# A DLRM tower on eight cores: table rows by predicated copies, x0 split before it is turned, and loads that wait for each other

## The chip, the cores and the metric

The kernel runs on the 8 cores of one Trainium2 chip. Cores 0 to 3 lie on one die (die 0), cores 4 to 7 on the other (die 1). Each core works on its own 128 of the 1024 batch rows and exchanges nothing with the others. The time is device microseconds of the slowest core.

A core has five engines that matter here: TensorE (PE, with its weight loads shown as PEld), VectorE (DVE), ScalarE (ACT), GpSimd (POOL), and SyncE (SP), which only issues transfers. All start each instruction in program order and wait on semaphores.

## What is computed

```python
# 39 embedding rows of 16 numbers for each of 1024 samples
e = stack([tbl_f[ids[:, f]] for f in range(39)], axis=1)        # [B, 39, 16]
# three layers; W of layer i is [128, 39, fields of Xi]
Xi = X0 = e
for W, b in ((W0, b0), (W1, b1), (W2, b2)):
    Xi = einsum('hjk,bjd,bkd->bhd', W, X0, Xi) + b
    res.append(Xi.sum(axis=2))                                  # [B, 128]
h = concat(res + [dense_ctx])                                   # [B, 400]
h = relu(h @ W_top1 + b_top1)
h = relu(h @ W_top2 + b_top2)
y = h @ W_top3
```

Of the 39 tables 17 have 1000 rows, 7 have 1250, and 15 have 12,500 or 125,000.

## The kernel before

**Rows of the small tables (the start).** The 24 small tables are loaded whole (`tab_a`, `tab_b`), cut into blocks: row id `r` lies on partition `r & 127` at place `r >> 7` of 8 (tables of 1000) or 10 (tables of 1250). PE spreads the ids over the partitions in six groups of four fields (L732), DVE and ACT turn each group into a one-hot matrix (L580 on DVE for the even groups, L447 and L450 on ACT for the odd ones), and a matmul (L751, `look_up`) fetches all 8 or 10 places of each field into PSUM. DVE then multiplies them by a 0/1 mask of the place (L592, `pick_rows`) and adds the places up (L601, `keep_rows`) into `emb`. There are eight groups of fields, one PSUM bank each. The 15 large tables are gathered by 15 indirect transfers that POOL issues (L379) one after another.

**x0.** ACT copies `emb` to a second half of its free axis (L480, L483), so that PE's 16 transposes (L767) turn it out twice, on partitions 0 to 63 and 64 to 127. The lower copy is rounded to fp32r (the high part), the upper copy has the rounded value subtracted (the low part): L486, L489, L490, L491 on ACT, L626, L628, L656 on DVE, L400 on POOL, in pieces of 16, 32 and 80 samples. `xs` holds both parts, and every later use of x0 is one matmul against the 0/1 matrix `sel`, which adds them.

**Layer 0 and layer 1.** Layer 0 multiplies shifted copies of x0 (L775 on PE, L639 on DVE) and contracts them with `w0_sb` (L792) in five chunks of samples. The first chunk is a chain of its own; the others are woven into layer 1. Layer 1 (`layer1`, L815, L820, L823) runs over 16 groups of 8 samples and ten PSUM banks for each: three fp32r matmuls a bank, with weights `w1_hi` and `w1_lo` that ACT rounds (L462) and DVE and POOL subtract (L618, L390) after `w1` has landed. The results are scaled and added by ACT, DVE and POOL. PE starts layer 1 when `w1_hi` is complete and x1 of the first chunk is there.

**The end.** The last contraction with `w2_sb` (L928) and three small dense layers.

**Loads.** SP issues all of them at once: ids, three pieces of tables, `w0a`, `w0b`, two halves of `w1`, biases, and the five weights of the top layers. Only `w2`, which takes the place of the tables, waits for the last look-up. ACT issues `eye` and `consts`.

Of the kernel before, what the change touches and what calls it, by code (L numbers as in the profile page):

```python
# [21 lines left out]
BT = B // CORES  # L22
# [9 lines left out]
FIELDS_A = [f for f in range(F) if ROWS_OF[f] == RA]  # L32
FIELDS_B = [f for f in range(F) if ROWS_OF[f] == RB]
# [25 lines left out]
RP = 64  # L59
# [8 lines left out]
FIRST_BS, SECOND_BS = SB * CHUNKS[0][1], SB * CHUNKS[1][1]  # L68
REST_COLS = COLS - SECOND_BS * D
# [99 lines left out]

def build(nc, a, y_out):  # L170
# [9 lines left out]
    with ctx:  # L180
# [20 lines left out]
        pick_a = sb("pick_a", [BT, NA, VA])  # L201
        pick_b = sb("pick_b", [BT, NB, VB])
        picked = sb("picked", [BT, 2, N])

        emb = sb("emb", [BT, 2 * RP, D])


        xs = sb("xs", [128, COLS], fp32r)
        x0_exact = sb("x0_exact", [128, REST_COLS])

        sel = sb("sel", [128, 1 + NT0, P0], fp32r)
# [51 lines left out]
        bc_banks = (z3_ps, mlp_ps)  # L263

        turned = y_ps[:, 0:TURN, :].rearrange("k y (d b) -> k (y d) b", b=BT)
        xs_db = xs[:, :].rearrange("k (b d) -> k d b", d=D)
        exact_db = x0_exact[:, :].rearrange("k (b d) -> k d b", d=D)
# [6 lines left out]
        blk_banks = (y_ps[:, 0, :], y_ps[:, 1, :], y_ps[:, 2, :], y_ps[:, 3, :], x1_ps[:, :], g_ps[:, :])  # L274
# [18 lines left out]
        w1_loaded = [sem(f"w1_loaded{k}") for k in range(2)]  # L293
# [3 lines left out]
        pad_cleared = sem("pad_cleared")  # L297
# [7 lines left out]
        pick_taken = sem("pick_taken")  # L305
        small_kept = sem("small_kept")
        gathered = [sem(f"gathered{k}") for k in range(2)]
        emb_doubled = sem("emb_doubled")
        sel_made = sem("sel_made")
        x0_turned = sem("x0_turned")  # L310
        x0_hi_made = sem("x0_hi_made")
        x0_upper_made = sem("x0_upper_made")
        x0_lo_made = sem("x0_lo_made")
        x0_exact_kept = sem("x0_exact_kept")
        x0_rest_made = sem("x0_rest_made")
# [37 lines left out]
        def _(sp):  # L353
# [5 lines left out]
            sp.dma_start(w0a_sb[:, :, :], a["w0a"]).then_inc(w0_loaded, 16)  # L359
            sp.dma_start(w0b_sb[:, :, :], a["w0b"]).then_inc(w0_loaded, 16)  # L360
            for k, cols in enumerate((slice(0, NBANK // 2 * N), slice(NBANK // 2 * N, F * H))):
                sp.dma_start(w1_sb[:, cols], a["w1"][:, cols]).then_inc(w1_loaded[k], 16)
# [656 lines left out]
```

## Time and profile before

| | us |
|---|---|
| median of three runs (lowest to highest) | 227.25 (226.75 to 227.37) |
| time of the profiled execution | 226.71 |
| its span, slowest core (7) | 224.9 |
| spans of die 0 (cores 0 to 3) | 218.0 to 219.8 |
| spans of die 1 (cores 4 to 7) | 223.8 to 224.9 |
| PE busy, share of the span | 88% |

The span runs from the first instruction to the last on one core; 1.8 us lie around it in the profiled execution (226.71 less 224.9). The page shows the slowest core. Every core's trace can be asked, and two cores that run the same program can be held against each other.

### The profile page before, as it was taken

The numbers are of one execution on the slowest core, as the hardware profiler recorded it, in microseconds if no ns is written. First come the engines' busy times: TensorE is split into PE (matmuls) and PEld (weight loads), VectorE is DVE, ScalarE is ACT, GpSimd is POOL, SyncE is SP. The second block draws the span as 40 slices with busy tenths as digits, with TensorE's granted clock in tenths as the row PEclk, the third lists the DMA queues.
The fourth block names the chain that finished last, engine by engine and source line by source line (L and its number), as shares of the span: only waits on it lengthen the run. The fifth ranks groups of instructions, "written<-read, shape, count | busy, mean of one in ns | idle before, by whom it ended". The sixth has DMA issues, their size and how long they took to land.

```text
span 224.9 us, 3049 instructions; the slowest of 8 cores (218.0 to 224.9 us)
## 1 busy us (share of the span) xinstructions
PE 197.8 (88%) x908; PEld 152.7 (68%) x908; DVE 135.4 (60%) x417; ACT 117.2 (52%) x365; POOL 141.6 (63%) x147
## 2 busy tenths in 40 slices
PE   8560394879999999999999999999999999999996
PEld 7560384656667767677777777766766675887994
DVE  2400599638666656576775667677667668787001
ACT  2220581574547756666776656666364444875002
POOL 4878157034475976797797978877756666785000
PEclk9885587999999999999999999999999999999999
DMA  6999519100000000000000000000000000000000
GB/s 134 271 301 323 170 62 320 78 0 3 3 0 0 0 1 0 3 1 0 0 1 3 0 0 0 1 0 0 3 0 1 1 1 0 3 0 0 3 0 0
DMA packets 2838, 9.50 MB, mean 42 GB/s; under 512 B 1035, under 2 KB 1548, under 8 KB 2438
## 3 DMA queue, kind: packets, MB, share of 16 engines
q1 hardware_dynamic: 2054, 9.08, 13.2%
q0 software_dynamic: 480, 0.12, 0.4%
q8 instruction: 7, 0.11, 0.2%
q10 hardware_dynamic: 288, 0.11, 0.2%
q14 instruction: 9, 0.07, 0.1%
HBM read 9.31 MB, written 0.00 MB: 41 GB/s over the span
## 4 chain that ended last, share of the span: by engine, by line
PE 70%; DVE 10%; ACT 8%; another core or an unknown queue 6%; issue 4%; ACTq 0%; DVEq 0%
PE y_ps L823 13%; PE y_ps L815 13%; PE y_ps L820 13%; PE x_ps L792 10%; PE g_ps L832 5%; PE y_ps L928 4%; DVE acc L684 3%; PE g_ps L775 3%; ACT scaled L507 3%; DVE emb L601 3%; PE y_ps L722 2%; DVE products L639 2%; PE y_ps L767 2%; ACT x_exact L491 1%
## 5 line engine op out<-in xcount | busy, mean ns | idle before, releaser
L507 ACT ACTIVATE scaled<-y_ps,x_t 128x128 f32<-128x128 f32 x296 | 84.8, 371 | 59.8 <-PE y_ps L823 59.4
L684 DVE SCALAR_TENSOR_TENSOR acc<-y_ps,x_t,acc 128x128 f32<-128x128 f32 x296 | 83.8, 343 | 29.7 <-PE y_ps L823 29.7
L419 POOL TENSOR_TENSOR scaled<-scaled 128x512 f32<-128x512 f32 x58 | 74.5, 1285 | 36.2 <-ACT scaled L507 34.2
L815 PE MATMUL y_ps<-w_hi,x_hi 128*128 128x512 f32 (+1 forms) x160 | 71.5, 447 | 0.4 <-ACT x_hi L497 0.4
L823 PE MATMUL y_ps<-w_hi,x_lo 128*128 128x512 f32 (+1 forms) x160 | 62.6, 392 | 0.1
L820 PE MATMUL y_ps<-w_lo,x_hi 128*128 128x512 f32 (+1 forms) x160 | 62.3, 390 | 0.0
L815 PEld LDWEIGHTS y_ps<-w_hi,x_hi 128*128 128x128 f32 x160 | 30.1, 188 | 11.2 <-issue 2.2
L820 PEld LDWEIGHTS y_ps<-w_lo,x_hi 128*128 128x128 f32 x160 | 30.1, 188 | 9.3 <-issue 3.8
L823 PEld LDWEIGHTS y_ps<-w_hi,x_lo 128*128 128x128 f32 x160 | 30.0, 188 | 7.6 <-DVE x_lo L644 1.3
L792 PE MATMUL x_ps<-products,w_sb 117*128 117x512 f32 (+1 forms) x70 | 29.4, 513 | 0.7 <-DVE products L639 0.2
L379 POOL DMA_INDIRECT emb<-in_tbl,ids_sb x15 | 14.3, 956 | 6.3 <-issue 3.8
L639 DVE TENSOR_TENSOR products<-l_left,g_ps 117x512 f32<-117x512 f32 (+1 forms) x28 | 16.6, 592 | 0.2 <-PE g_ps L775 0.2
L775 PE MATMUL g_ps<-xs,sel 128*117 128x512 f32 (+1 forms) x33 | 14.1, 428 | 3.0 <-DVE xs L656 1.6
L792 PEld LDWEIGHTS x_ps<-products,w_sb 117*128 117x128 f32 x70 | 12.8, 190 | 5.3 <-DVE products L639 1.7
L679 DVE SCALAR_TENSOR_TENSOR acc<-y_ps,x_t,b_rows 128x128 f32<-128x128 f32 x16 | 5.6, 347 | 15.7 <-PE y_ps L823 12.2
L832 PE MATMUL g_ps<-diag,x 128*128 128x320 f32 x32 | 11.8, 452 | 1.7 <-DVE products L639 1.0
L423 POOL TENSOR_TENSOR scaled<-scaled 128x256 f32<-128x256 f32 x16 | 11.7, 734 | 1.3
L447 ACT ACTIVATE scaled<-y_ps,consts 128x512 f32<-128x512 f32 x3 | 2.1, 687 | 19.1 <-remote 9.8
L429 POOL TENSOR_TENSOR scaled<-scaled,acc 128x256 f32<-128x256 f32 x15 | 11.1, 738 | 1.2
L592 DVE TENSOR_TENSOR picked<-y_ps,pick_a 128x512 f32<-128x512 f32 x4 | 2.8, 692 | 14.9 <-remote 14.0
L411 POOL TENSOR_TENSOR diag<-x_t,consts 128x312 f32<-128x312 f32 x15 | 11.5, 769 | 0.1
L775 PEld LDWEIGHTS g_ps<-xs,sel 128*117 128x117 f32 x33 | 5.9, 178 | 7.9 <-issue 3.6
(104 smaller groups left out, 186.8 us busy)
## 6 DMA issues: line engine op xcount, KB each, us to landing
w_sb<-in_w SPq DMA_DIRECT2D x1, 2496.0 KB
g_sb<-in_w SPq DMA_DIRECT2D x1, 1280.0 KB
g_sb<-in_w SPq DMA_DIRECT2D x1, 1216.0 KB
wt_sb<-in_wt SPq DMA_DIRECT2D x1, 768.0 KB
w_sb<-in_tables SPq DMA_DIRECT2D x1, 576.0 KB
w_sb<-in_tables SPq DMA_DIRECT2D x1, 560.0 KB
w_sb<-in_tables SPq DMA_DIRECT2D x1, 512.0 KB
wt_sb<-in_wt SPq DMA_DIRECT2D x1, 512.0 KB
```

The costliest lines, as they stand in the source:

```text
L379: pool.indirect_dma_start(out=emb[:, n, :], out_offset=None, in_=a[f"tbl_{ORDER[n]}"], in_offset=bass.IndirectOffsetOnAxis(ap=ids_sb[:, n: ...
L419: nc.gpsimd.tensor_tensor(total, total, scaled[:, k, n, :], ALU.add).then_inc(pool_step, 1)
L423: nc.gpsimd.tensor_tensor(total[:, 0:2 * H], total[:, 0:2 * H], total[:, 2 * H:], ALU.add).then_inc(pool_step, 1)
L507: end = nc.scalar.activation(scaled[:, g % 2, i, m * H:(m + 1) * H], y_ps[:, (NBANK * g + n) % YRING, m * H:(m + 1) * H], ACT.Copy, scale= ...
L639: nc.vector.tensor_tensor(products[:, t, 0:w], l0_left[:, q % 2, 0:w], spread_bank(q, t)[0:P0, 0:w], ALU.mult).then_inc(products_made, 1)
L684: nc.vector.scalar_tensor_tensor(into, y, x, into, ALU.mult, ALU.add).then_inc(stepped, 1)
L775: mm(spread_bank(q, t)[0:P0, 0:w], sel[:, 1 + t, :], xs[:, at:at + w], start=True, stop=True).then_inc(spread_made, 1)
L792: mm(x1_ps[:, 0:WIDTH[q]], w0_sb[:, t, :], products[:, t, 0:WIDTH[q]], start=t == 0, stop=t == NT0 - 1).then_inc(products_used, 1)
L815: mm(out, hi, w1_hi[:, cols], start=True, stop=False)
L820: mm(out, hi, w1_lo[:, cols], start=False, stop=False)
L823: mm(out, lo, w1_hi[:, cols], start=False, stop=True).then_inc(y_made, 1)
L832: mm(g_ps[:, 0:FS * SB], x2[:, g % 2, :], diag[:, g % 2, :, :].rearrange("c j b -> c (j b)"), start=True, stop=True).then_inc(g_made, 1)
```

## The change

- **Tables.** One of the 17 tables of 1000 rows is stored like the tables of 1250, so there are 16 fields of 8 places and 8 of 10. Their look-ups fill whole banks (`LOOKS`): banks 0 to 3, then 4 and 5, and last bank 0 again.
- **Picking rows.** The masks are integers. For each place there is one `copy_predicated` from PSUM into `emb`: eight for the first 16 fields (256 elements a partition each), ten for the next 6 fields (96), ten for the last 2 (32). Each waits for the one ahead of it.
- **The split.** `emb_x` holds the rounded part in columns 0 to 38 and the rest in 39 to 77, made while the samples are on the partitions. Sixteen matmuls against a rounded unit matrix turn it to 78 partitions. ACT copies the lower eight of the 16 numbers out of PSUM and DVE the upper eight, in the three pieces of samples; `x0_exact` and POOL's subtraction are gone.
- **Order on ACT.** Rounding `emb` stands ahead of rounding `w1`, and its second part ahead of the last two banks of `w1`.
- **Loads.** SP waits between them: biases after the first table piece, `w0a` after the second, `w0b` after the third, `w1` in four pieces with about two transfers outstanding. The top layers' weights wait for `x1_hi_made`, and `w2` follows in three pieces. ACT issues `consts` ahead of `eye`.

```diff
-GROUPS = [(f, min(f + GA, NA), VA) for f in range(0, NA, GA)] + \
-         [(f, min(f + GB, NS), VB) for f in range(NA, NS, GB)]
+LOOKS = [(y, f, f + GA, VA) for y, f in zip(range(4), range(0, NA, GA))] + \
+        [(y, f, min(f + GB, NS), VB) for y, f in zip((4, 5, 0), range(NA, NS, GB))]
+PICKS = ((0, 4, 0, NA, VA), (4, 6, NA, NA + 2 * GB, VB), (0, 1, NA + 2 * GB, NS, VB))
+LOOKS_BEFORE = (4, 6, 7)
+W1_PIECES = ((0, 3), (3, 5), (5, 8), (8, 10))
+W2_PIECES = 3
...
+            sp.wait_ge(tab_a_loaded[0], 16)
             sp.dma_start(bias[:, 0:3 + C1 + C2], a["bias"]).then_inc(bias_loaded, 16)
...
+            sp.wait_ge(tab_a_loaded[1], 16)
+            sp.dma_start(w0a_sb[:, :, :], a["w0a"]).then_inc(w0_loaded, 16)
+            sp.wait_ge(tab_b_loaded, 16)
+            sp.dma_start(w0b_sb[:, :, :], a["w0b"]).then_inc(w0_loaded, 16)
+            for k, (n0, n1) in enumerate(W1_PIECES):
+                cols = slice(n0 * N, min(n1 * N, F * H))
+                if k == 1:
+                    sp.wait_ge(w0_loaded, 32)
+                elif k > 1:
+                    sp.wait_ge(w1_loaded[k - 2], 16)
+                sp.dma_start(w1_sb[:, cols], a["w1"][:, cols]).then_inc(w1_loaded[k], 16)
+            sp.wait_ge(x1_hi_made, 1)
...
+            act.wait_ge(place_copied, VA + 2 * VB)
+            nc.scalar.activation(emb_x[:, 0:NS, :], emb[:, 0:NS, :], ACT.Copy).then_inc(emb_hi_made, 1)
+            for k, (n0, n1) in enumerate(W1_PIECES):
+                if k == len(W1_PIECES) - 1:
+                    act.wait_ge(gathered[0], 16 * (LAST_GATHERS - NS))
+                    nc.scalar.activation(emb_x[:, NS:LAST_GATHERS, :], emb[:, NS:LAST_GATHERS, :], ACT.Copy).then_inc(emb_hi_made, 1)
+                act.wait_ge(w1_loaded[k], 16)
...
-                nc.vector.tensor_tensor(picked[:, i % 2, 0:n * v * D].rearrange("b (p d) -> b p d", d=D),
...
+                for p in range(v):
+                    if p > 0:
+                        dve.wait_ge(place_copied, sum(w for *_, w in PICKS[:i]) + p)
+                    nc.vector.copy_predicated(into, masks[:, :, :, p].unsqueeze(3).broadcast_to([BT, ys, fs, D]), rows[:, :, :, p, :]
+                                              ).then_inc(place_copied, 1)
...
+            for i in range(len(LOOKS)):
+                if i == len(LOOKS) - 1:
+                    warm(WARM[1], x1_ps)
...
-                end = nc.tensor.transpose(y_ps[:, d // DY, (d % DY) * BT:(d % DY + 1) * BT], emb[:, :, d], eye[:, :])
+                end = mm(y_ps[0:RX, d // DY, (d % DY) * BT:(d % DY + 1) * BT], emb_x[:, :, d], eye_r[:, :], start=True, stop=True)
```

**Order, first place: DVE from the picking of rows to x0.** Before, the multiplies and sums alternate (`picked` is the scratch between them, `emb` the result, `w_lo` the low part of `w1`):

```order
L592 TENSOR_TENSOR picked<-y_ps,pick_a 128x512 [waits looked_up,small_kept]
L601 TENSOR_REDUCE emb<-picked 128x64 [waits pick_taken]
L592 TENSOR_TENSOR picked<-x_ps,pick_a 128x128 [waits looked_up,small_kept]
L601 TENSOR_REDUCE emb<-picked 128x64 [waits pick_taken]
L592 TENSOR_TENSOR picked<-g_ps,pick_b 128x480 [waits looked_up,small_kept]
L601 TENSOR_REDUCE emb<-picked 128x16 [waits pick_taken]
L618 TENSOR_TENSOR w_lo<-g_sb,w_hi 128x512 [waits w1_hi_made] x5
L626 CAST xs<-y_ps 64x16x16 [waits x0_turned]
L628 TENSOR_TENSOR xs<-y_ps,xs 64x16x16 [waits x0_upper_made]
```

With the change, at the same place:

```order
L611 COPY_PREDICATED emb<-pick_a,y_ps 128x256 [waits place_copied] x7
L611 COPY_PREDICATED emb<-pick_b,y_ps 128x96 [waits looked_up]
L611 COPY_PREDICATED emb<-pick_b,y_ps 128x96 [waits place_copied] x9
L611 COPY_PREDICATED emb<-pick_b,y_ps 128x32 [waits looked_up]
L611 COPY_PREDICATED emb<-pick_b,y_ps 128x32 [waits place_copied] x9
L622 TENSOR_TENSOR emb_x<-emb,emb_x 128x384 [waits emb_hi_made]
L629 TENSOR_TENSOR w_lo<-g_sb,w_hi 128x512 [waits w1_hi_made] x5
L622 TENSOR_TENSOR emb_x<-emb,emb_x 128x192 [waits emb_hi_made]
L633 CAST emb_x<-emb 128x48 [waits gathered1]
L635 TENSOR_TENSOR emb_x<-emb,emb_x 128x48 [waits emb_last_hi_made]
L644 CAST xs<-y_ps 78x8x16 [waits x0_turned]
L644 CAST xs<-y_ps 78x8x32
```

The subtractions that made the low part of x0 moved from behind the turn to ahead of it, two of them behind the five steps of `w_lo`.

**Second place: ACT from `sel` to the first copies of x0.** Before:

```order
L462 ACTIVATE w_hi<-g_sb 128x512 [waits w1_loaded0]
L462 ACTIVATE w_hi<-g_sb 128x512 x4
L462 ACTIVATE w_hi<-g_sb 128x512 [waits w1_loaded1]
L462 ACTIVATE w_hi<-g_sb 128x512 x3
L462 ACTIVATE w_hi<-g_sb 128x384
L480 ACTIVATE emb<-emb 128x384 [waits small_kept]
L483 ACTIVATE emb<-emb 128x192 [waits gathered0]
L483 ACTIVATE emb<-emb 128x48 [waits gathered1]
L486 ACTIVATE xs<-y_ps 64x16x16 [waits x0_turned]
```

With the change:

```order
L471 ACTIVATE eye_r<-eye 128x128 [waits eye_loaded]
L473 ACTIVATE emb_x<-emb 128x384 [waits place_copied]
L482 ACTIVATE w_hi<-g_sb 128x512 [waits w1_loaded0]
L482 ACTIVATE w_hi<-g_sb 128x512 x2
L482 ACTIVATE w_hi<-g_sb 128x512 [waits w1_loaded1]
L482 ACTIVATE w_hi<-g_sb 128x512 [waits w1_loaded2]
L478 ACTIVATE emb_x<-emb 128x192 [waits gathered0]
L482 ACTIVATE w_hi<-g_sb 128x512 [waits w1_loaded3]
L482 ACTIVATE w_hi<-g_sb 128x384
L502 ACTIVATE xs<-y_ps 78x8x16 [waits x0_turned]
```

All ten roundings of `w1` moved behind the last predicated copy.

**Third place: SP, whose queue issues the loads.** Before, up to `w2` (`w_sb<-in_w`):

```order
L359 DMA w0a_sb<-in_w0a 117x896
L360 DMA w0b_sb<-in_w0b 117x896
L362 DMA g_sb<-in_w 128x2560
L362 DMA g_sb<-in_w 128x2432
L363 DMA bias<-in_bias 128x9
L367 DMA wt_sb<-in_wt 128x1536
L369 DMA w_sb<-in_w 128x4992 [waits looked_up]
```

With the change (`g_sb` is where `w1` lands):

```order
L363 DMA bias<-in_bias 128x9 [waits tab_a_loaded0]
L366 DMA w0a_sb<-in_w0a 117x896 [waits tab_a_loaded1]
L368 DMA w0b_sb<-in_w0b 117x896 [waits tab_b_loaded]
L376 DMA g_sb<-in_w 128x1536
L376 DMA g_sb<-in_w 128x1024 [waits w0_loaded]
L376 DMA g_sb<-in_w 128x1536 [waits w1_loaded0]
L376 DMA g_sb<-in_w 128x896 [waits w1_loaded1]
L381 DMA wt_sb<-in_wt 128x1536 [waits x1_hi_made]
L386 DMA w_sb<-in_w 128x1664 [waits late_loaded,looked_up]
```

Each load but the tables and the first piece of `w1` now stands behind a wait for an earlier one.

## Rows read from the trace of the kernel before

**Rows 1.** The page of core 7: head, and DMA share in 40 slices of 5.62 us.
```profile
span 224.9 us, 3049 instructions; the slowest of 8 cores (218.0 to 224.9 us)
...
DMA  6999519100000000000000000000000000000000
```
**Rows 2.** All cores: span and mean granted clock.
```profile
core 0: 219.4 us, clock 0.961
core 1: 219.8 us, clock 0.961
...
core 7: 224.9 us, clock 0.954
```
**Rows 3.** Core 7 by stretches of 5 us: start:end, busy us by engine, then clock.
```profile
core 7: us, PE busy (x) PEld busy (x) DVE busy (x) ACT busy (x) POOL busy (x), PEclk, DMA share, GB/s
...
20.00:25.00 5.00, 0.00 (x0) 0.00 (x0) 0.00 (x0) 0.00 (x0) 3.02 (x2) 0.50 0.83 239
...
35.00:40.00 5.00, 3.00 (x14) 3.00 (x15) 4.85 (x9) 0.91 (x3) 2.97 (x4) 0.70 0.96 323
```
**Rows 4.** Core 0 by the same stretches.
```profile
20.00:25.00 5.00, 0.00 (x0) 0.00 (x0) 4.93 (x9) 2.95 (x6) 3.68 (x3) 0.71 0.91 243
```
**Rows 5.** Core 7, chain that ended last: start, us, what.
```profile
11.05 13.94 another core or an unknown queue
...
34.81 1.21 DVE emb L601 x2
...
36.04 0.52 ACT emb L480
...
37.00 3.62 PE y_ps L767 x16
```
**Rows 6.** Core 7, timeline of ACT: start, us, instruction, idle before.
```profile
25.23 0.69 ACT L447 ACTIVATE scaled<-y_ps,consts 128x512 f32<-128x512 f32 x1 [9.76 <-remote]
...
27.56 5.19 ACT L462 ACTIVATE w_hi<-g_sb 128x512 fp32r<-128x512 f32 x10
...
45.94 2.33 ACT L491 ACTIVATE x_exact<-y_ps 64x1280 f32<-64x1280 f32 x1
```
**Rows 7.** Core 7, timeline of PE, from the first spread of x0 to layer 1.
```profile
42.01 0.35 PE L775 MATMUL g_ps<-xs,sel 128*117 128x256 f32 x1 [0.52 <-DVE xs L628]
...
46.43 1.54 PE L792 MATMUL x_ps<-products,w_sb 117*128 117x256 f32 x6
49.55 0.47 PE L775 MATMUL g_ps<-xs,sel 128*117 128x512 f32 x1 [1.57 <-DVE xs L656]
...
50.32 0.40 PE L815 MATMUL y_ps<-w_hi,x_hi 128*128 128x512 f32 x1
```
**Rows 8.** Core 0, timeline of PE: the fourth group of look-ups.
```profile
13.90 1.11 PE L751 MATMUL y_ps<-w_sb,scaled 128*128 128x128 f32 x8
```
**Rows 9.** Core 0, chain that ended last: the last gather.
```profile
20.94 10.20 DMA emb<-in_tbl,ids_sb
```
**Rows 10.** Core 0, transfers: KB, us from issue to landing.
```profile
g_sb<-in_w SPq DMA_DIRECT2D x1, 1216.0 KB, 19.3
...
emb<-in_tbl,ids_sb POOLq DMA_INDIRECT x15, 7.7
```
**Rows 11.** Core 7, DVE groups by shape, 0 to 50 us: count, busy, mean ns.
```profile
L592 DVE TENSOR_TENSOR picked<-y_ps,pick_a 128x512 f32<-128x512 f32 x4 | 2.8, 692 | 14.9 <-remote 14.0 <-PE y_ps L751 0.9
...
L639 DVE TENSOR_TENSOR products<-l_left,g_ps 117x256 f32<-117x256 f32 x2 | 0.8, 411 | 0.0
...
L592 DVE TENSOR_TENSOR picked<-x_ps,pick_a 128x128 f32<-128x128 f32 x1 | 0.3, 291 | 0.0
...
L621 DVE TENSOR_SCALAR bias<-bias 128x1 f32<-128x1 f32 x1 | 0.1, 139 | 0.0
```
**Rows 12.** Core 0, ACT groups by shape, 0 to 50 us.
```profile
L483 ACT ACTIVATE emb<-emb 128x192 f32<-128x192 f32 x1 | 0.3, 348 | 0.0
```
**Rows 13.** Core 4, timeline of PE: the transposes.
```profile
34.65 2.07 PE L767 MATMUL y_ps<-eye,emb 128*128 128x128 f32 x16 [1.70 <-ACT emb L483]
```

More of the change, by code:

```diff
@@ L31 @@
 RA, RB = 1000, 1250
-FIELDS_A = [f for f in range(F) if ROWS_OF[f] == RA]
-FIELDS_B = [f for f in range(F) if ROWS_OF[f] == RB]
+IN_A = 16
+FIELDS_A = [f for f in range(F) if ROWS_OF[f] == RA][:IN_A]
+FIELDS_B = [f for f in range(F) if ROWS_OF[f] == RA][IN_A:] + [f for f in range(F) if ROWS_OF[f] == RB]
 BIG = [f for f in range(F) if ROWS_OF[f] > RB]
@@ L200, in build @@
         place_of = sb("place_of", [BT, NS], i32)
[L201 to L211, printed above, removed]
+        pick_a = sb("pick_a", [BT, NA, VA], i32)
+        pick_b = sb("pick_b", [BT, NB, VB], i32)
+        emb = sb("emb", [BT, F, D])
+        emb_x = sb("emb_x", [BT, RX, D], fp32r)
+        eye_r = sb("eye_r", [128, 128], fp32r)
+        xs = sb("xs", [RX, COLS], fp32r)
+        sel = sb("sel", [RX, 1 + NT0, P0], fp32r)
         x0_t = sb("x0_t", [128, NT, F])
@@ L292, in build @@
         w0_loaded = sem("w0_loaded")
-        w1_loaded = [sem(f"w1_loaded{k}") for k in range(2)]
+        w1_loaded = [sem(f"w1_loaded{k}") for k in range(len(W1_PIECES))]
         bias_loaded = sem("bias_loaded")
@@ L559, in _ @@
             nc.vector.memset(h1[:, 0, :], 0.0).then_inc(warm_made, 1)
-            for at in (0, RP):
-                nc.vector.memset(emb[:, at + F:at + RP, :], 0.0).then_inc(pad_cleared, 1)
             dve.wait_ge(ids_loaded, 16)
@@ L597, in keep_rows @@
[L597 to L602 removed]
+                y0, y1, f0, f1, v = PICKS[i]
+                pick, at = (pick_a, f0) if v == VA else (pick_b, f0 - NA)
+                ys, fs = y1 - y0, (f1 - f0) // (y1 - y0)
@@ L604, in _, with make_emb_lo @@
             dve.wait_ge(picks_made, 2)
-            for n in range(SPREAD_AHEAD):
+            for n in range(N_BC):
                 make_one_hot(n)
-            for i in range(len(GROUPS)):
+            for i in range(len(PICKS)):
                 pick_rows(i)
-                if SPREAD_AHEAD + i < N_BC:
-                    make_one_hot(SPREAD_AHEAD + i)
-                if i > 0:
-                    keep_rows(i - 1)
-            keep_rows(len(GROUPS) - 1)
+            def make_emb_lo(f0, f1, k):
+                dve.wait_ge(emb_hi_made, k)
+                nc.vector.tensor_tensor(emb_x[:, F + f0:F + f1, :], emb[:, f0:f1, :], emb_x[:, f0:f1, :].bitcast(fp32), ALU.subtract).then_inc(emb_lo_made, 1)
@@ L756, in _ @@
                 spread_blocks(n)
-            for i in range(len(GROUPS)):
+            for i in range(len(LOOKS)):
+                if i == len(LOOKS) - 1:
+                    warm(WARM[1], x1_ps)
                 look_up(i)
```

152 lines of the change are left out of this document (68 added, 84 removed).

## Prediction

> **What bounds the kernel now.** I read the page's head first, then the spans of all cores, then the same stretches on a core of each die, then the chain of waits up to layer 1, and last the engines one by one around it. The head and the spans [rows 1, 2] say that the time is made on die 1: core 7 ends at 224.9 us, cores 0 and 1 at 219.4 and 219.8. The program is the same, so the question is where 5.5 us part. Layer 1 begins on core 7 at 50.32 [rows 7], and 224.9 - 50.32 = 174.6 us follow. On core 0 the same 174.6 would put layer 1 at 44.8. So the dies differ ahead of layer 1 only, and the change touches nothing behind it but the time of the late loads. All that I have to find is the start of layer 1, which I call L: span = L + 174.6, and time = span + 1.8 by the profiled execution.
>
> On core 7 the chain stands at 11.05 for 13.94 us on "another core or an unknown queue" [rows 5], and ACT too stands for 9.76 us until 25.23 [rows 6]. From 20 to 25 us DVE, ACT and PE of core 7 did nothing, while DVE of core 0 was busy for 4.93 us [rows 3, 4]. No row names what DVE and ACT waited for; PE shows nothing in that stretch either, so it was no work of PE's. What holds for both dies is a DMA share of 0.83 and 0.91. I call this the stall. After it DVE picks until 36.0, ACT doubles, PE turns x0 from 37.00 for 3.62 [rows 5], the first spread is at 42.01, and layer 1 follows 8.31 later [rows 7].
>
> On core 0, with no stall, something else ends last: the final gather, issued at 20.94, which takes 10.20 us [rows 9], while the gathers' median is 7.7 [rows 10].
>
> **Does the spacing end the stall?** For it: the stall falls in the stretch in which all loads but `w2` are issued and most unfinished, and not in that of `w2`: from 35 to 40 us core 7 moves 323 GB/s at a share of 0.96 and DVE is busy for 4.85 of 5 us [rows 3]. One transfer at full rate does not stop DVE; what is different earlier is how many transfers are pending at once. With the change, beside the gathers, three (the tables) and later two are. Against it: core 0 had the same queue and no stall, and the gathers remain. I take it that the stall goes, at 6 in 10, and work out L from core 0.
>
> The Trainium skill says in "SBUF — State Buffer", under "Who interferes with whom", that DMA never contends with a compute engine; by that rule the stall has another cause and the spacing leaves it. That is the third case below. The `w2` stretch agrees with the rule, the idle stretch does not yet contradict it.
>
> **The sum, without a stall.** (1) The four look-ups of the 16 fields end on core 0 at 13.90 + 1.11 = 15.0 [rows 8]. `eye` now lands behind `consts`, and its cast and the spreads of ids follow: I add 0.5. 15.5.
>
> (2) The copies. The trace has no predicated copy. The nearest are products from PSUM: 411 ns for 256 elements, 291 for 128, and 139 for one element [rows 11]. On that line 96 elements take 253 and 32 take 176; a step that waits for the one ahead of it adds about 0.02. So 8 x 0.43 + 10 x 0.27 + 10 x 0.20 = 8.1 us. Bounds: if the waits hid in the pipeline, some 1.5 less; if the engine took two cycles for an element, the increment of 120 ns for 128 elements [rows 11] counts once more, 8 x 0.24 + 10 x 0.09 + 10 x 0.03 = 3.1 more. I take 8.1, by the nearest rows; before, picking took from 25.0 to 36.0 with a one-hot in it, so this part gains about 2. It ends at 23.6. The twelve warming matmuls and the last look-up lie under the 96-element copies.
>
> (3) ACT rounds `emb` in 0.52 [rows 5] and only then `w1`: 24.2, and eight banks at 0.52 (ten took 5.19 [rows 6]) give 28.3. Before, these ran under the picking, for nothing; this is what the new order costs, 4.2 us on the path. Then the rounding of the gathered rows, 0.35 [rows 12]: 28.7. DVE is through five `w_lo` steps by then and needs three short steps, about 0.7: 29.4. POOL's part of `w_lo` starts earlier than on core 7 before and is wanted only at the sixth bank.
>
> Do the loads keep up? Before, the second half of `w1` landed 19.3 after its issue, at about 24.5 [rows 10]. The bytes ahead of it are the same; the waits of SP add a landing and an issue here and there, hidden by the transfer that is still running. I expect 25 to 26.5 for the last piece, which ACT wants at 28.7. The Trainium skill advises in "DMA: Bandwidth & Descriptors", "Rules for kernel authors", to issue a DMA early and wait on it late; by that, spacing can only cost, here at most the lateness beyond 28.7. The last gathers, issued at 20.94, meet only `w1` and no top-layer weights, so I expect them by 27, within the median of 7.7 [rows 10].
>
> (4) Turning x0. 16 transposes took 3.62 on core 7 and 2.07 on core 4 [rows 5, 13]; core 7's mean granted clock from 35 to 40 us was 0.70 [rows 3], so part of its 3.62 ran at the lower level of 1.2 GHz. The new ones are 78 columns of fp32r weights instead of 128 of fp32. Between 2.0 and 3.6 I take 3.0, as PE idles ahead of them: 32.4.
>
> (5) The copies out of PSUM. Before, a cast, a subtraction that waits for it, and the hand-over take 42.01 - 40.62 = 1.4; now ACT has its half earlier and DVE needs one step of 128 elements: 0.6. First spread at 33.0. (6) From the first spread to the last step of layer 0 the rows give 46.43 + 1.54 - 42.01 = 5.96. Before, PE then waited for DVE's subtraction, itself behind ACT's 2.33 us for `x_exact` [rows 6, 7]. That goes: all three pieces are copied by 128, 256 and 640 elements a partition, under the layer 0 chain, in gaps. What is late next is ACT's x1, about 0.5, with the three spreads under it, so 6.75 instead of 8.31. L = 39.8.
>
> (7) Span 214.4, time 216.2; core 1 was 0.4 above core 0 [rows 2]; and the median of the runs is 0.5 above the profiled execution. That makes **217.0**, 4.5% under 227.25.
>
> **What is costed at nothing.** POOL's subtraction of the last piece is off the chain and its removal gives nothing. The five top-layer loads and the three of `w2` now run beside layer 1, from about 40 to 60 us, and are wanted after 200; if they stopped DVE or ACT as in the stall, each us of it beyond the slack of layer 1 would come back.
>
> **The rivals.** *The stall is shortened or moves, or the gathers stay late.* If the last gather lands at 31.1 as before [rows 9], the turn starts at 31.6 and the time is 219.2. If DVE and ACT of die 1 come free at 19 to 20 instead of 25, some 4 to 5 us are added: 221.5. This gives 218.8 to 224. Chance 0.18.
>
> *The stall stays until 25.* Look-ups are done; one one-hot of 0.75 and 8.1 of copies end at 34.2, then ACT's 0.52 + 4.2 + 0.35, 0.7, 3.0, 0.6 and 6.75 give L = 50.4, against 50.32. The gains of (2), (5) and (6) are eaten by (3). Time 226.8 to 227.3: no change. The idle rows of die 1 speak for it, as nothing in them names a transfer. Chance 0.12.
>
> *Slower: the order on ACT.* With the stall in place, the 28 copies must take less than 8.2 us or the roundings behind them arrive later than before. At two cycles an element they take 11.2 and the time is 230. Without the stall the same 3.1 give 220, still faster. Chance of slower 0.10.
>
> **How the numbers follow.** The forecast has 0.60. Its own range is 213.5 (copies 1.5 shorter, turning 1.0 shorter, one us of the rest) to 218.8. The range should leave out 2 in 10: it reaches over the shortened stall and half of the case of no change, 213 to 227. A change of 0.3%, 0.7 us, is about what a measurement of this kernel can tell. Faster: 0.60 + 0.18 + a little of the third case = 0.79; within: 0.11; slower: 0.10.
>
> **What would show it.** Right: the cores of both dies within 1.5 us of each other; DVE on die 1 without idle time over 2 us between 11 and 25; predicated copies of 0.43, 0.27 and 0.20 us; layer 1 at about 40; no wait of PE for `xs` between layer 0's last step of the first chunk and layer 1. Wrong: an idle stretch on die 1 that ends near 25 as before (third case), ACT waiting for pieces of `w1` or DVE for the last gathers after 29, copies twice as long, or PE losing its 99% busy share while the late loads run.

## The result and the profile after

| | us |
|---|---|
| median after, 4 executions (lowest to highest) | 233.94 (231.72 to 236.52) |
| median before, in the same comparison | 227.12 (226.75 to 227.37) |
| ratio after to before, fast executions, 95% interval | 1.0234 (1.016 to 1.0307) |
| profiled execution, and its slowest core (3) | 231.72, 229.9 |

The change makes the kernel slower, by 2.3% by the ratio and by 3.0% by the two medians. Medians take in all executions, while the ratio, here and below, leaves out those marked slow for a lower granted clock on one die, and so rests here on 231.72 and 232.97. The forecast was 217.0 with a range of 213 to 227. The spans of all cores, first view of the changed kernel, against [rows 2]:

```profile
core 0: 228.6 us, clock 0.963
...
core 3: 229.9 us, clock 0.941
core 4: 217.2 us, clock 0.969
...
core 7: 217.1 us, clock 0.969
```

The profiled execution is the quickest of the four, and the trace says nothing of the 2.2 us between it and the median. One die ends at 217.1 to 219.2, 2.7 to 4.8 us above the span of 214.4 that was forecast, and the other at 228 to 230. The longer die was die 1 before; here it is die 0, which is not the kernel's doing (next section). The timeline of DVE on core 3 shows where the time went (start, us, instruction, idle time before it and its releaser):

```profile
9.02 0.75 DVE L595 TENSOR_SCALAR scaled<-x_ps,consts 128x512 f32<-128x512 f32 x1 [0.70 <-PE x_ps L748]
24.95 0.75 DVE L595 TENSOR_SCALAR scaled<-x_ps,consts 128x512 f32<-128x512 f32 x1 [15.19 <-remote]
25.62 3.79 DVE L611 COPY_PREDICATED emb<-pick_a,y_ps 128x256 f32<-128x256 int32 x8
29.30 5.28 DVE L611 COPY_PREDICATED emb<-pick_b,y_ps 128x96 f32<-128x96 int32 x20
35.17 0.56 DVE L622 TENSOR_TENSOR emb_x<-emb,emb_x 128x384 fp32r<-128x384 f32 x1 [0.59 <-ACT emb_x L473]
35.69 3.10 DVE L629 TENSOR_TENSOR w_lo<-g_sb,w_hi 128x512 fp32r<-128x512 f32 x5
39.58 0.55 DVE L622 TENSOR_TENSOR emb_x<-emb,emb_x 128x192 fp32r<-128x192 f32 x1 [0.79 <-ACT emb_x L478]
40.05 1.24 DVE L633 CAST emb_x<-emb 128x48 fp32r<-128x48 f32 x1
41.33 1.21 DVE L635 TENSOR_TENSOR emb_x<-emb,emb_x 128x48 fp32r<-128x48 f32 x1
```

The stall is there, 15.19 us until 24.95, where [rows 5] had 13.94 until 25.0. The copies and the chain behind them follow. ACT on the same core, against [rows 6]:

```profile
21.18 0.69 ACT L459 ACTIVATE scaled<-g_ps,consts 128x512 f32<-128x512 f32 x1 [11.97 <-remote]
...
34.62 0.52 ACT L473 ACTIVATE emb_x<-emb 128x384 fp32r<-128x384 f32 x1 [6.88 <-DVE emb L611]
35.05 4.25 ACT L482 ACTIVATE w_hi<-g_sb 128x512 fp32r<-128x512 f32 x8
39.20 0.34 ACT L478 ACTIVATE emb_x<-emb 128x192 fp32r<-128x192 f32 x1
```

POOL's part of `w_lo` on this core runs beside DVE's last short steps:

```profile
38.33 6.34 POOL L407 TENSOR_TENSOR w_lo<-g_sb,w_hi 128x512 fp32r<-128x512 f32 x5 [15.15 <-ACT w_hi L482]
```

And PE on core 3 from the turning of x0 to layer 1, against [rows 5, 7]:

```profile
42.68 2.44 PE L784 MATMUL y_ps<-eye_r,emb_x 128*78 128x128 f32 x16 [7.71 <-DVE emb_x L635]
...
46.60 0.56 PE L792 MATMUL g_ps<-xs,sel 78*117 78x256 f32 x1
...
49.59 3.37 PE L810 MATMUL x_ps<-products,w_sb 117*128 117x256 f32 x8
...
55.09 0.47 PE L836 MATMUL y_ps<-w_hi,x_hi 128*128 128x512 f32 x1
```

Layer 1 begins at 55.09, and 229.9 - 55.09 = 174.8 us follow, as before: the whole difference between the two traces lies ahead of it. On the stalled die, core 7 before against core 3 after, the picks end at 36.0 and 34.6, the turn starts at 37.0 and 42.7, the first spread is at 42.0 and 46.6, layer 1 at 50.3 and 55.1. So the copies gained 1.4, the stretch from the last pick to the turn lost 7.1, and the turn with its copies gained 1.1.

The same terms against the forecast, from the rows above and the same rows of core 4, which had no stall:

| term, us | forecast | core 4 | core 3 |
|---|---|---|---|
| picking starts | 15.5 | 15.0 | 25.6 |
| predicated copies | 8.1 | 8.8 | 9.0 |
| ACT: `emb`, eight banks, gathered rows | 5.1 | 5.0 | 5.0 |
| DVE's short steps | 0.7 | 3.0 | 3.0 |
| turn to first spread, from the end of the short steps | 3.6 | 4.0 | 4.1 |
| first spread to layer 1 | 6.75 | 6.7 | 8.5 |
| layer 1 begins | 39.8 | 42.5 | 55.1 |

### The profile page after: what moved, and what is told of

The parts are those of the page before. It is cut to its first block, busy times and chain, and to the rows that moved or that the text cites. A ratio compares the mean times of both kernels' runs of the same rounds, so it can differ in the third digit from the quotient of the medians.

```text
span 229.9 us, 3106 instructions; the slowest of 8 cores (217.1 to 229.9 us)
## 1 busy us (share of the span) xinstructions
PE 202.4 (88%) x932; PEld 156.9 (68%) x932; DVE 134.5 (59%) x431; ACT 113.2 (49%) x364; POOL 138.1 (60%) x146
## 4 chain that ended last, share of the span: by engine, by line
PE 74%; DVE 8%; ACT 7%; another core or an unknown queue 7%; issue 3%; ACTq 0%
PE y_ps L844 13%; PE y_ps L836 13%; PE y_ps L841 13%; PE x_ps L810 12%; PE g_ps L853 4%; PE y_ps L949 4%; PE g_ps L792 4%; DVE acc L700 3%; ACT scaled L524 3%; ACT w_hi L482 2%; PE y_ps L767 2%; PE y_ps L738 2%; DVE products L658 2%; PE x_ps L734 1%
## 5 line engine op out<-in xcount | busy, mean ns | idle before, releaser
L810 PE MATMUL x_ps<-products,w_sb 117*128 117x512 f32 (+1 forms) x70 | 30.9, 538 | 0.7 <-DVE products L658 0.2
L396 POOL DMA_INDIRECT emb<-in_tbl,ids_sb x15 | 14.3, 956 | 6.2 <-issue 3.8
L810 PEld LDWEIGHTS x_ps<-products,w_sb 117*128 117x128 f32 x70 | 13.9, 206 | 5.7 <-DVE products L658 1.7
L792 PE MATMUL g_ps<-xs,sel 78*117 78x512 f32 (+1 forms) x33 | 14.9, 450 | 0.7 <-ACT g_sb L531 0.6
L407 POOL TENSOR_TENSOR w_lo<-g_sb,w_hi 128x512 fp32r<-128x512 f32 (+1 forms) x5 | 6.3, 1299 | 15.2 <-ACT w_hi L482 15.2
L595 DVE TENSOR_SCALAR scaled<-x_ps,consts 128x512 f32<-128x512 f32 x3 | 2.3, 751 | 16.1 <-remote 15.2
L459 ACT ACTIVATE scaled<-g_ps,consts 128x512 f32<-128x512 f32 x3 | 2.1, 687 | 19.0 <-remote 14.5
```

Source lines behind the costliest of these rows:

```text
L396: pool.indirect_dma_start(out=emb[:, n, :], out_offset=None, in_=a[f"tbl_{ORDER[n]}"], in_offset=bass.IndirectOffsetOnAxis(ap=ids_sb[:, n: ...
L792: mm(spread_bank(q, t)[0:P0, 0:w], sel[:, 1 + t, :], xs[:, at:at + w], start=True, stop=True).then_inc(spread_made, 1)
L810: mm(x1_ps[:, 0:WIDTH[q]], w0_sb[:, t, :], products[:, t, 0:WIDTH[q]], start=t == 0, stop=t == NT0 - 1).then_inc(products_used, 1)
```

## The experiments

### What makes the stall

**The kernel before, once more.** 

> The kernel before, unchanged, to see whether the idle stretch of DVE and ACT up to 25 us belongs to a die or to the program. If it belongs to the program (the timing of its transfers and waits on that die), die 1 is again the slow one, by about 5 us, and die 0 has no idle stretch. If it falls on a die by chance, die 0 may be the slow one in one of the two executions. Time 227 in either case.

227.13 us, ratio 1.0005 (0.9982 to 1.0029). In the traced execution the stalled die was die 0:

```profile
core 1: 225.7 us, clock 0.970
...
core 5: 217.1 us, clock 0.969
```

Which die stalls is not a matter of the program, nor does it change from one execution to the next: it goes with the chip. The runs were taken on five chips. Of the executions with the 15 gathers in one series, 83 have the spans of all cores on record. In 81 of them the longer die is the same on a given chip, die 0 on three chips and die 1 on two; in the remaining two the other die was the longer one, with its cores at mean granted clocks of 0.80 to 0.87. Why only one die stalls, and what sets which, stayed open in all runs.

**The changed kernel with the loads of before.**

```diff
-            sp.wait_ge(tab_a_loaded[0], 16)
...
-                    sp.wait_ge(w0_loaded, 32)
...
-W1_PIECES = ((0, 3), (3, 5), (5, 8), (8, 10))
+W1_PIECES = ((0, 5), (5, 10))
```

> The changed kernel with the loads of the kernel before: all issued at once, w1 in two halves, w2 in one piece after the last look-up. Theory S (the waits of SP brought the stall to die 0): the stall is on die 1 again, as before, die 0 ends near 219, die 1 near 227 to 229, time about 229 to 231. Rival C (the stall comes with the predicated copies, the order of eye and consts or the banks that the ids are spread into, not with the loads): die 0 stays at 228 to 230 and die 1 near 217.

233.68 us (231.45 to 236.14), against 233.94 with spacing, and DVE of die 0 idle until 24.4 to 25.4. So the spacing does not end the stall, and no effect of it on the time is seen. Theory S and rival C cannot be told apart by the die, as the chip sets it. The spacing does shorten the gathers: on core 4 their median from issue to landing is 7.1 us here and 5.0 in the changed kernel, but nothing waited for them in either.

**The changed kernel with the bulk loads behind the last look-up.**

```diff
             sp.dma_start(b1_rows[:, :], ...).then_inc(bias_loaded, 16)
+            sp.wait_ge(looked_up, len(LOOKS))
             sp.wait_ge(tab_a_loaded[1], 16)
```

> The changed kernel with w0 and w1 loaded only after the last look-up, so that between about 8 and 20 us only the tables' rest and the gathers are in flight. Theory D (bulk loads beside the look-ups stall DVE and ACT): no stall on either die; w1 then lands about 12 us after the last look-up (3.3 MB at 270 GB/s), near 31, and the time is set by it, about 222. Theory G: the stall stays on one die until about 21 to 25, loads start after it, and the time is 235 or more.

244.81 us; DVE of die 0 is still idle until 22 to 25.7, with neither `w0` nor `w1` in flight. The bulk loads of `w0` and `w1` are not the cause.

**The changed kernel without gathers, and with four of fifteen.**

```diff
-            for n in range(NS, F):
+            for n in range(NS, NS + 4):
```

The rows that are not gathered are zeros.

> The changed kernel without the 15 gathers: POOL clears those rows instead, so the 15 large tables are left out of the result. Theory G (the stall comes from POOL's indirect transfers, whose issue goes on until 21 us): no stall on either die, all cores near 217, time about 219. Rival D (it comes from the bulk loads): die 0 still idle until about 24 to 25 and near 229.

> The changed kernel with 4 of the 15 gathers; the rows of the other 11 large tables are cleared by POOL and are missing from the result. POOL's issue then ends near 8 us instead of 21. Theory G1 (DVE and ACT are held up as long as POOL issues gathers and about 4 us more): no idle stretch beyond 12 us on either die, all cores 216 to 219. Rival G2 (any gather in flight under the bulk loads sets it off, and it lasts until the loads end): DVE of one die idle to about 24 as before, and that die near 229.

Without gathers 222.63 us (ratio 0.9791, 0.9499 to 1.0082), with four 221.03 (0.9724, 0.9666 to 0.9783), two executions each, and no stall on any core of either: DVE's longest idle time between 9 and 22 us is 3.73 us. The spans with four:

```profile
core 0: 218.6 us, clock 0.961
...
core 6: 218.7 us, clock 0.977
```

The stall belongs to POOL's series of gathers, and four are too few for it.

**The same fifteen gathers in two batches,** in the changed kernel and (as `looked_up, 8`) in the kernel before:

```diff
             for n in range(NS, F):
+                if n == NS + 6:
+                    pool.wait_ge(looked_up, 6)
                 pool.indirect_dma_start(
```

> The changed kernel with the one edit that POOL issues 6 gathers and then waits for the sixth look-up before the other 9. Theory A (the stall alone makes one die 10 us slower): no stall, layer 1 at 42.5 to 44.5 on all cores, time 219 to 222. Theory B (the stall moves with the gathers): one die still ends at 225 or later, time 228 to 234.

> The kernel before with the one edit that POOL issues 7 gathers and then waits for the last look-up of the tables in two groups before the others. Theory A (the stall is the gathers' and makes the slow die of the kernel before too): both dies end at 218 to 222, time 220 to 223. Theory B (the slow die is slow for another reason): one die stays at 224 to 225.5, time 226 to 228.

(The edit has six gathers in the first batch, and not the seven of the expectation.) In both, the stall is gone on all eight cores, on a chip on which the unchanged kernel before has it. The longest idle time of DVE between 9 and 22 us, on core 2 of the changed kernel:

```profile
14.48 0.75 DVE L597 TENSOR_SCALAR scaled<-x_ps,consts 128x512 f32<-128x512 f32 x1 [3.73 <-PE x_ps L750]
```

Nothing was left out, so this shows it best. Yet the changed kernel takes 228.50 (ratio 1.0061, 1.0023 to 1.010) and the kernel before 229.86 (1.0122, 1.0048 to 1.0195). In the latter the last gather is late; POOL's and ACT's timelines on core 3:

```profile
27.18 0.94 POOL L381 DMA_INDIRECT emb<-in_tbl,ids_sb  x1 [0.27 <-issue]
```
```profile
36.92 0.24 ACT L485 ACTIVATE emb<-emb 128x48 f32<-128x48 f32 x1 [2.78 <-DMA emb<-in_tbl,ids_sb]
```

From issue to use this one took 9.7 us, beside `w2` and all other loads; the median of the 15 gathers on this core, from issue to landing, is 8.1. In the changed kernel with two batches, whose `w2` waits, that median is 5.1. What kept that kernel at 228.5 is the next question.

**Do the stalled engines lack instructions, or a message?** The changed kernel with fillers that wait for nothing:

```diff
+                for c in range(8 * (n // 2), 8 * (n // 2) + 8):
+                    nc.vector.memset(fill_d[:, c:c + 1], 0.0)
                 dve.wait_ge(blocks_spread, n + 1)
```

> The changed kernel with idle fillers that wait for nothing: 8 small memsets of scratch (about 0.06 to 0.15 us each) in DVE's program ahead of its wait before each of its three one-hots, and 4 small copies of one column (about 0.2 us each) in ACT's ahead of its wait before each of its three. Theory A (in the stall DVE and ACT have no instructions to run, as PE had none in its matmuls that wait for nothing): on the stalled die fillers themselves stand behind idle time of several us, or come in one by one with gaps, and the idle time is not in front of the one-hots alone. Theory B (the engines have their instructions, but the message from PE comes late): all fillers run behind each other at once, and the 10 to 15 us of idle time stand between the last filler and the one-hot. Time 232 to 236 by either.

234.03 us, with die 1 stalled. DVE and PE on core 7:

```profile
11.34 0.17 DVE L599 MEMSET fill_d<- 128x1 f32 x8
25.82 0.75 DVE L601 TENSOR_SCALAR scaled<-x_ps,consts 128x512 f32<-128x512 f32 x1 [14.30 <-remote]
```
```profile
14.19 0.39 PE L754 MATMUL x_ps<-eye_bf,block_bf 128*128 128x128 bf16 x4
```

All fillers ran at once, and PE's spread, for which the one-hot waits, ended at 14.6; DVE went on at 25.8. With 24 more instructions in its program DVE stopped at the same one-hot. On the other three cores of die 1, and on ACT, the fillers too ran at once and the idle time followed them. This is what a late release looks like, and 11.2 us of the 14.3 have no cause on PE. It is not settled, though, for another run shows PE itself standing still with nothing to wait for (40 warming matmuls, below).

### What remains once the stall is gone

**POOL's steps hold up DVE's.** On core 3 of the changed kernel with two batches, the view of one tile gives, with least, median and longest of five durations in ns:

```profile
L631 DVE TENSOR_TENSOR w_lo<-g_sb,w_hi x5: 685/687/8859, 26.0 to 28.5; 128x512 fp32r<-128x512 f32 x5
```

One step took 8.86 us instead of 0.69, while POOL was busy from 28.86 to 36.77:

```profile
28.46 8.86 DVE L631 TENSOR_TENSOR w_lo<-g_sb,w_hi 128x512 fp32r<-128x512 f32 x1
```
```profile
28.86 2.09 POOL L405 TENSOR_TENSOR w_sb<-w0a_sb,w0b_sb 117x896 f32<-117x896 f32 x1
30.91 5.86 POOL L409 TENSOR_TENSOR w_lo<-g_sb,w_hi 128x512 fp32r<-128x512 f32 x5
```

On all eight cores one DVE step stood so: on four of them this one, 8.9 us, and on the others the subtraction of 192 elements, 7.7 us where it takes 0.35 alone. Two runs take POOL's steps away from there, first in the changed kernel with one series of gathers:

```diff
+            pool.wait_ge(emb_lo_made, 3)
             for n in range(NBANK_DVE, NBANK):
```

> The changed kernel with one more wait: POOL begins its part of w_lo only when DVE has made the last part of emb_x. Theory P (DVE's last two steps of 48 elements took 1.24 and 1.21 us because POOL subtracts at the same time): they fall to about 0.2 each, layer 1 starts 2 us earlier on both dies. If they are slow for another reason, nothing changes, or POOL's later part makes layer 1 wait at its sixth bank.

The cast and the subtraction of 48 elements, core 4:

```profile
L634 DVE CAST emb_x<-emb x1: 181/181/181, 29.7 to 29.7; 128x48 fp32r<-128x48 f32 x1
L636 DVE TENSOR_TENSOR emb_x<-emb,emb_x x1: 208/208/208, 29.9 to 29.9; 128x48 fp32r<-128x48 f32 x1
```

0.18 and 0.21 us where the changed kernel had 1.24 and 1.21. The turn starts at 30.26 on core 4 instead of 31.91. The time is 232.65 against 233.94 all the same, because six cores now need 8.6 to 9.9 us from first spread to layer 1; the two others need 6.8 (the clock, below). With two executions the 1.3 us between the times are not clear of noise.

Then with two batches, the sum of `w0` moved between them as well:

```diff
                 if n == NS + 6:
+                    pool.wait_ge(w0_loaded, 32)
+                    nc.gpsimd.tensor_tensor(w0_sb[:, :, :], w0a_sb[:, :, :], w0b_sb[:, :, :], ALU.add).then_inc(w0_folded, 1)
                     pool.wait_ge(looked_up, 6)
```

> The changed kernel with the gathers in two batches (6, then 9), POOL's sum of the two parts of w0 moved between the batches, and POOL's part of w_lo made to wait for DVE's third short step. Theory A (a step of DVE stands still as long as POOL runs tensor_tensor steps behind each other, 7.7 to 8.9 us in the kernel with the split alone): no DVE step of this stretch over 0.75 us, the turn starts at 30 to 32 instead of 36.6 to 38.6, layer 1 at 40 to 43, time 217 to 221. Theory B (that step waits for something else, such as the gathers' landings): the long step or an equal idle time stays, time 226 or more.

223.79 us (ratio 0.9836, 0.9718 to 0.9955), 4.7 less than without these moves. No DVE step is long, and the turn starts at 31.8 to 34.5 instead of 36.6 to 38.6. That is up to 2.5 us later than expected, since the last gather ends last:

```profile
33.24 0.19 DVE L636 CAST emb_x<-emb 128x48 fp32r<-128x48 f32 x1 [1.74 <-DMA emb<-in_tbl,ids_sb]
```

The Trainium skill describes a lock of this kind in "SBUF — State Buffer", "Who interferes with whom": DVE and GpSimd share a port pair, whoever issues first has it for the whole instruction, and the other stands still. The traces agree that the one stands still for the other, but not on the rest. On core 3 the DVE step began 0.4 us ahead of POOL's and still ended behind them, and it stood for all of the series, 2.09 + 5.86 us, and not for one instruction. In the changed kernel, on the other hand, the two short steps took 1.24 and 1.21 us, each about one of POOL's five steps (6.34 us together). What decides between one step and the series stays open.

**ACT's order.** In the changed kernel, `emb` is rounded behind `w1` instead of ahead of it:

```diff
-            act.wait_ge(place_copied, VA + 2 * VB)
...
             for k, (n0, n1) in enumerate(W1_PIECES):
...
+            act.wait_ge(place_copied, VA + 2 * VB)
```

> The changed kernel with ACT rounding all of w1 ahead of emb, as in the kernel before. Theory O (the slowdown comes mostly from roundings of w1 that stand behind the copies, about 4.2 us on the path): on the stalled die ACT rounds w1 at 28 to 33, the second part of emb is ready near 35.5, and DVE's five w_lo steps (3.1) become the late ones; layer 1 starts near 51 to 52 instead of 54 to 55, time near 229. If the slowdown lies elsewhere (halved clock, DVE's small steps), under 1 us is gained.

230.85 us, ratio 1.0139 (1.0005 to 1.0274) against 1.0234: 3.1 us less than the changed kernel by the medians and 2.2 by the ratios, whose intervals overlap. The trace shows it more clearly. On the stalled die the turn now starts 5.3 to 5.9 us after the last pick, where the changed kernel had 8.1 on all four cores. So 2.2 to 2.8 of the 4.2 us that the roundings of `w1` put on the path come back.

**All reorderings together,** with one series of gathers: ACT's order, POOL's wait, and on DVE the short steps ahead of `w_lo`, two of whose steps go under the turn and three under layer 0.

> Everything together: ACT rounds w1 first, POOL waits for emb_x, and DVE makes emb_x before any w_lo, two of whose steps stand under PE's turning of x0 and three under layer 0. On the stalled die the copies end near 34.6, x0 is turned at 36.5 to 39, layer 1 starts near 46 to 47, time 222 to 224, faster than both kernels. If the clock of PE or the stall itself sets the start, it stays above 226.

226.64 us against 227.26. With the stall in place, everything that was repaired brings the changed kernel back to the time of before, and not to the 222 to 224 that were expected.

**The copies alone,** in the kernel of before:

> The kernel before with the predicated copies alone in place of products and sums of the picks; loads, roundings, transposes and the three pieces out of PSUM as before. Theory A (the copies are a gain of 1.4 us on the die with the stall, and the loss of the changed kernel comes from the roundings of w1 and the short steps behind the copies): picks end at about 34.6 on the slow die, layer 1 at 48.5 to 49.5, time 225.5 to 226.5. Theory B (the copies themselves are the loss): picks end at 36 or later, time 227 or more.

226.75 us, ratio 0.9986 (0.996 to 1.0012), between the two theories. On the stalled cores layer 1 began at 48.8 to 50.5, against 49.2 to 50.3 before. The copies are not the loss; their gain is too small for this measurement.

**The reordered kernel with two batches.**

> The changed kernel with four edits: ACT rounds the last bank of w1 before emb; POOL waits for DVE's third short step before its part of w_lo; DVE makes the exact parts of emb ahead of w_lo and puts three of the five w_lo steps behind layer 0's beginning; and POOL issues only 6 of the 15 gathers, then waits for the sixth look-up before the other 9. Theory A (a long unbroken series of gathers stops DVE and ACT of one die, and once their work with PE is through it can stop nothing of weight): DVE and ACT have no idle time over 3 us between 11 and 22 us on any core, the last gather lands at 28 to 31, the turn starts at 29 to 32 on both dies, layer 1 at 38 to 42, both dies within 2.5 us of each other, time 215 to 219. Theory B (what stops them is the number of gathers, wherever they stand): an idle stretch of 5 us or more appears on one die between 17 and 32, and the time stays at 225 to 230, as with the same order and all gathers in one series (226.64).

222.77 us, ratio 0.9819 (0.9768 to 0.987): no stall, the turn at 31.1 to 33.2. Layer 1 begins at 41.6 to 43.9 on four cores and at 45.2 to 46.1 on the other four, 9.6 us behind the first spread on core 3. PE's granted clock says why (columns as in [rows 3]), core 3 and then core 0 of this kernel:

```profile
35.00:40.00 5.00, 4.95 (x18) 4.03 (x18) 3.29 (x10) 2.01 (x3) 4.49 (x6) 0.50 0.01 2
40.00:45.00 5.00, 5.00 (x15) 4.08 (x14) 2.92 (x5) 0.24 (x1) 0.76 (x1) 0.53 0.00 0
```
```profile
40.00:45.00 5.00, 5.00 (x25) 1.00 0.00 0
```

Core 3 ran layer 0 at the lower level of 1.2 GHz, core 0 was back at 2.4. On both, PE had been idle for 8.4 to 8.7 us ahead of the turn, so the idle time alone does not tell which of the two follows.

**More warming matmuls ahead of the turn.**

```diff
-            warm(WARM[1], x1_ps)
+            warm(40, x1_ps)
             pe.wait_ge(eye_rounded, 1)
```

> The reordered kernel with the gathers in two batches, and one edit: 40 warming matmuls instead of 12 ahead of the turning of x0, so that PE is busy until about 31 us instead of 24. Theory A (the clock that PE is granted after idling is what makes layer 1 start 9.6 us after the first spread on four cores and 6.7 on the others): from first spread to layer 1 6.6 to 7.0 us on all eight cores, layer 1 at 41.5 to 43.5, time 219 to 220.5. Theory B (those 3 us have another cause, the clock only goes with it): 9.6 us remain on some cores and the time stays at 222 to 223.5.

224.65 us, ratio 0.9874 (0.9752 to 0.9996), where 219 to 220.5 were expected. The 3 us are the clock: on the four cores of die 0, whose granted clock was 1.00 from 40 to 45 us, layer 1 starts 6.6 us behind the first spread on every one, and core 5, at 0.50 from 35 to 40, needs 9.7. But the turn came at 38 there instead of 32, and PE's timeline on core 0 has something new:

```profile
21.30 4.76 PE L739 MATMUL x_ps<-eye 128*128 128x128 f32 x39
27.02 0.27 PE L739 MATMUL x_ps<-eye 128*128 128x128 f32 x1 [0.95 <-issue]
28.43 0.51 PE L739 MATMUL x_ps<-eye 128*128 128x128 f32 x3 [1.15 <-issue]
30.56 0.37 PE L739 MATMUL x_ps<-eye 128*128 128x128 f32 x1 [1.62 <-issue]
31.26 6.90 PE L739 MATMUL x_ps<-eye 128*128 128x128 f32 x36 [0.33 <-issue]
```

These matmuls wait for nothing, and between 26 and 31 us PE of die 0 got one to three at a time. In that time POOL issued the last gathers of the second batch, to 29.4. Behind the gaps the granted clock was 0.52 from 30 to 35 us, so that the last 36 took 6.90 us where 39 had taken 4.76. On die 1 the same matmuls ran through. Such gaps, of 0.2 to 2.6 us, come here and in the three runs that follow only on cores of the die that stalls on that chip in the kernel before. So two batches take away the stall ahead of the copies, but seemingly not what causes it: by the place of the gaps, a second batch of seven or nine still disturbs that die, at a time when DVE and ACT mostly wait for nothing from PE.

**The findings in one kernel:** gathers in batches of 8 and 7 with the sum of `w0` between, ACT rounding `emb` ahead of the last two pieces of `w1`, four `w_lo` steps on DVE while it waits for the gathers, POOL's part behind, 36 warming matmuls. Then the same with 6 and 9, the second batch after the fourth look-up.

> All findings in one kernel: 8 gathers, POOL's sum of w0, then 7 gathers after the sixth look-up; ACT rounds emb before the last two pieces of w1; DVE takes four w_lo steps while it waits for the gathers; POOL's part of w_lo after DVE's third short step; 36 warming matmuls. If every measured term holds: no stall, the last gather lands at 29 to 30.5, the turn at 30 to 31, first spread at 34 to 35, layer 1 at 40.8 to 42, time 217.5 to 219.5. If eight gathers in a row already bring the stall: idle time of DVE over 3 us between 11 and 22 on one die and a time of 221 to 226.

> As the kernel with 8 and 7 gathers, but 6, and then 9 after the fourth look-up. By the same terms the second batch starts 1.9 us earlier than after the sixth look-up and the last gather lands at 29.5 to 31; time 217.5 to 219.5. If a batch that runs while the last look-ups and one-hots are still to come brings the stall: idle time of DVE or ACT over 3 us between 16 and 24, time 221 to 226.

222.13 us (ratio 0.9756, 0.966 to 0.9852) and 223.97 (0.9855, 0.9771 to 0.994). Between 9 and 22 us neither has DVE idle over 5 us. With eight gathers in a row cores 1 to 3, of the die that stalls on this chip, have idle times of 3.9 to 4.9 us there; 3.7 is the most without gathers or with six in a row. Two cores of this kernel, 5 and 6, met no gap on PE and no lower clock:

```profile
core 5: 214.3 us, clock 1.000
core 6: 214.1 us, clock 1.000
```

They end where the forecast had put the span (214.4), with the turn at 29.8 and layer 1 at 39.5, though with another order of steps than the forecast's. The others lose to the gaps on PE (turn at up to 35.8) or to the clock (9.7 us behind the first spread on core 4).

**Fewer warming matmuls, released one by one.**

```diff
-            warm(36, x1_ps)
+            warm(12, x1_ps)
+            pe.wait_ge(emb_hi_made, 1)
+            warm(6, x1_ps)
             pe.wait_ge(eye_rounded, 1)
             pe.wait_ge(emb_hi_made, 2)
+            warm(2, x1_ps)
```

> The kernel with 8 and 7 gathers (222.13), with 12 warming matmuls at once, 6 after ACT's rounding of emb and 2 after that of the gathered rows, in place of 36 at once. If the 36 delayed the turn on the die where PE stood still between them: the turn at 30 to 32.5 on all cores instead of up to 35.8, layer 1 at 40 to 43 where the granted clock stays up, time 218.5 to 221.5. If the clock falls on some cores in layer 0 as it does with 12 alone: 9.6 us from first spread to layer 1 there, layer 1 at 44 to 46, time 221 to 223.

220.95 us (220.19 to 221.80), ratio 0.9736 (0.9644 to 0.9828). The turn starts at 29.9 to 32.2 on all cores.

```profile
core 2: 215.6 us, clock 0.976
...
core 7: 219.3 us, clock 0.977
```

In the traced execution seven cores end at 215.6 to 217.2, with 6.6 to 8.3 us from first spread to layer 1. Core 7, at a granted clock of 0.50 from 35 to 40 us, needs 9.6 and sets the time. The median lies below those of the kernel before and of the changed kernel, by 2.6% by the ratio to the one before.

## Why the prediction was wrong

- **Does the spacing end the stall?** This is the step that failed. It was reasoned from the number of pending transfers in SP's queue. With the spacing DVE of die 0 still stood idle, 15.19 us until 24.95 on core 3. Taking the spacing away changed nothing, with `w0` and `w1` held back until the look-ups were through the stall was still there, and taking out or splitting the gathers ended it. The "Against it" of that paragraph, that the gathers remain, was the cause. The rule of the Trainium skill that DMA never contends with a compute engine ("SBUF — State Buffer", "Who interferes with whom") would have kept the stall, as it came about; whether its reason holds here is open, since the stall came and went with transfers, those that POOL issues.
- **The third case, the stall stays,** gave 226.8 to 227.3 and L = 50.4. L was 55.1. The 4.7 us between are mis-sized terms: the short steps 2.3, the clock 1.7, the copies 0.9 (table above; the rest is within 0.5). By its own terms the copies would have ended at 33.9 and not at 34.2 (25.0 + 0.75 + 8.1). The median lies a further 2.2 us above the traced execution. In the longest one, 236.52, core 3 spans 234.7 us at a mean granted clock of 0.92, against 0.941 in the trace, so the clock has a part in them.
- **(1)** Without a stall the picking starts at 15.0 on cores 4 and 7, and at 15.9 and 16.8 on 5 and 6, against 15.5.
- **(2)** A little low: 0.47, 0.30 and 0.225 us a copy against 0.43, 0.27 and 0.20. The bound of two cycles an element, 0.67 us for the first kind (0.43 + 0.24), was far off.
- **(3)** ACT's part held to 0.1 us. The prediction saw that the new order puts 4.2 us on the path, and that this decides where the stall stays. DVE's "about 0.7" was the term sized worst: 3.0, since POOL's part of `w_lo`, set down as "wanted only at the sixth bank", runs at that moment; with it out of the way the last two of the steps took 0.18 and 0.21 us. It was costed at nothing for what waits for it, not for what it stops.
- **(4), (5)** 3.0 + 0.6 against 4.0: the turn itself took 2.4, and behind it the warming matmuls at half clock (eight in 2.02 us on core 3, where 24 had taken 2.84 before) and the copies take the rest.
- **(6)** 6.7 on core 4, as forecast, though the terms named, 5.96 and 0.5, make only 6.5. On core 3, at the lower clock, 8.5; up to 9.9 in other runs. A single value for this term was too narrow.
- **(7)** The 174.6 us behind L held (174.8); PE stayed at 99% while the late loads ran beside layer 1, and the loads kept up.
- **The rival "slower: the order on ACT"** had the sign, and its 230 us are near the result, but by luck, for its mechanism did not come: the copies were not at two cycles. Its condition, that roundings behind the copies arrive later than before while the stall stays, is what happened: it speaks of less than 8.2 us for the copies, and they took 9.0.

## What to carry to other kernels

Work that stands in the shadow of a stall is free; moved behind the stall's end it is not, so the order of ACT should have been judged for both dies. Before costing a step on DVE, look at what POOL does in the same microseconds, since a run of its `tensor_tensor` steps can hold a small DVE step for one of them, 1.2 us, or for the whole run, 8 us. And a cause of idle time is best tested by halving the suspects one at a time: here the loads were the obvious ones and the fifteen gathers the real one. And before two kernels are compared by their dies, look which die is the longer one on that chip.

## What had not been expected

- A series of 15 gathers stops DVE and ACT of the four cores of one die, mostly for 10 to 16 us; 4 do not, a first batch of 6 does not, 8 in a row bring idle times of 3.9 to 4.9 us on some cores. Neither the loads of `w0` and `w1` nor their spacing matter. Which die it is goes with the chip. Whether POOL's issuing or the transfers themselves do it was not separated. By what path stays open: DVE's fillers speak for a late release, PE's gaps of 0.2 to 2.6 us among matmuls without waits for a lack of instructions, and both may be one thing.
- One DVE step of 0.69 us took 8.86 beside a series of POOL steps, though it had begun 0.4 us ahead of them.
- A predicated copy out of PSUM costs 0.47 us for 256 elements a partition, 0.30 for 96 and 0.225 for 32, with the wait for the one ahead.
- After the same idle time on PE, 8.4 and 8.7 us, one core ran at 2.4 GHz from 40 to 45 us and another still at a granted clock of 0.53: cores with the same program differ by 3 us ahead of layer 1.
